# A four-stage transformer kernel with new operation places, a two-halves small network and fewer scaling steps

## What was changed

- Small network: the two samples of a tile lie on the lower and upper 64 partitions, with 32 columns. The second layer becomes two products with zero-padded weights.
- Last network: one power of a four-wide operand gives 1/sqrt(v+eps) and 1/sqrt((1+eps)v+eps^2), which is the scale of both normalisations. The chain of five small VectorE steps and a second power is gone, and h3 is made ahead of y3.
- Route: x1 and the rms scale are made with fewer VectorE operations.
- High slot halves: ScalarE makes all four; VectorE made two of them.
- ORDER and STEPS_AT have new places.

```diff
-ORDER = [("first", 0), ("first", 1), ("first", 2), ("first", 3), ("first", 4), ("second", 0, 0), ("second", 0, 1), ("second", 0, 2),
-         ("second", 0, 3), ("first", 5), ("first", 6), ("first", 7), ("first", 8), ("first", 9), ("second", 1, 0), ("second", 1, 1),
+ORDER = [("first", 0), ("first", 1), ("first", 2), ("first", 3), ("first", 4), ("first", 5), ("second", 0, 0), ("second", 0, 1),
+         ("second", 0, 2), ("first", 6), ("first", 7), ("second", 0, 3), ("first", 8), ("first", 9), ("second", 1, 0), ("second", 1, 1),
...
 STEPS_AT = {
-    "pe": {"attend": (0, 1, 3, 4, 11, 14, 21, 21, 21, 25, 27, 27, 29, 31, 32), "feed": (4, 5, 18), "turn": (0,),
-           "route": (5, 12, 18, 20, 20, 27, 28, 28), "later_consts": (9, 17), "first_route": (8, 8, 15, 17, 17, 27, 28, 30),
-           "first_consts": (4, 10, 10), "last_attend": (0, 6, 11, 13, 13, 13, 13, 13, 13, 28, 28, 29, 29, 32, 32),
-           "last_feed": (9, 23, 32)},
-    "dve": {"attend": (0, 0, 0, 2, 3, 3, 9, 14, 14, 15, 22, 22, 22, 23, 26, 28, 32), "feed": (0, 1, 16), "turn": (1,),
-            "route": (1, 5, 6, 10, 18, 19, 19, 19, 22, 22, 27, 29), "later_consts": (9, 17), "split_later": (8, 8),
-            "last_attend": (0, 5, 6, 6, 6, 14, 14, 21, 21, 21, 25, 25, 25, 25, 25, 25, 32), "last_feed": (1, 24, 32)},
-    "act": {"attend": (0, 1, 4, 16, 16, 20, 20, 20, 23, 24, 24, 29, 32), "feed": (6, 8), "turn": (2,),
-            "route": (2, 11, 17, 20, 21, 23, 23, 26, 29, 30), "later_consts": (9, 17), "split_later": (8, 8),
+    "pe": {"attend": (0, 1, 3, 4, 9, 12, 21, 21, 22, 26, 27, 27, 29, 31, 32), "feed": (3, 5, 13), "turn": (0,),
+           "route": (6, 11, 18, 20, 21, 28, 32, 32), "later_consts": (9, 17), "first_route": (8, 8, 15, 17, 17, 27, 28, 30),
+           "first_consts": (4, 10, 10), "last_attend": (1, 1, 1, 1, 1, 1, 1, 5, 5, 13, 13, 13, 16, 16, 21),
+           "last_feed": (4, 10, 22)},
+    "dve": {"attend": (0, 0, 0, 1, 5, 11, 11, 13, 14, 15, 22, 22, 22, 25, 27, 29, 32), "feed": (0, 0, 13), "turn": (0,),
+            "route": (0, 1, 6, 8, 14, 20, 20, 20, 21, 22, 29, 32, 32), "later_consts": (9, 17), "split_later": (8, 8),
+            "split_first": (20, 26), "last_attend": (1, 1, 1, 3, 3, 3, 3, 3, 3, 4, 10, 20, 20, 20, 20, 21, 22),
+            "last_feed": (8, 9, 25)},
+    "act": {"attend": (0, 1, 4, 10, 11, 19, 20, 21, 23, 23, 24, 28, 31), "feed": (4, 4), "turn": (3,),
+            "route": (3, 16, 16, 20, 20, 21, 21, 32, 32, 32), "later_consts": (9, 17), "split_later": (8, 8),
-            "last_attend": (0, 0, 0, 4, 6, 10, 14, 20, 31, 31, 31, 31, 32), "last_feed": (31, 32)},
-    "pool": {"attend": (0, 26, 29), "feed": (0, 0), "turn": (1, 22), "route": (0, 5), "later_consts": (9, 17),
-             "first_route": (3, 8), "first_consts": (4,), "last_attend": (9, 15, 32), "last_feed": (6, 16)},
+            "last_attend": (1, 4, 7, 8, 8, 8, 8, 20, 21, 21, 21, 21, 24), "last_feed": (21, 29)},
+    "pool": {"attend": (0, 20, 32), "feed": (2,), "turn": (5, 27), "route": (2, 10), "later_consts": (9, 17),
+             "first_route": (3, 8), "first_consts": (4,), "last_attend": (2, 23, 26), "last_feed": (20,)},
...
-        m2_rows = ctx.enter_context(nc.sbuf_tensor("m2_rows", [MH, MH], fp32))
-        m2T = ctx.enter_context(nc.sbuf_tensor("m2T", [MH, MH], fp32))
-        m3_wide = ctx.enter_context(nc.sbuf_tensor("m3_wide", [MH, 64], fp32))
+        m2_rows = ctx.enter_context(nc.sbuf_tensor("m2_rows", [MH, 2, MH], fp32))
+        m2_half = sb("m2_half", 2, MH)
+        m3_half = sb("m3_half", 2, 64)
...
-                pool.wait_ge(s["f_pow_asked"], nth(g, 2, 1))
-                pool.tensor_tensor(f_pow[:, :], f_pow_in[:, :], power[:, 0:T], ALU.pow).then_inc(s["f_pow_ready"], 1)
+                pool.wait_ge(s["f_pow_asked"], nth(g, 1, 1))
+                pool.tensor_tensor(f_pow[:, :], f_pow_in[:, :], power[:, :], ALU.pow).then_inc(s["f_pow_ready"], 1)
                 yield
 
             def feed(g):
-                pool.wait_ge(s["f_pow_asked"], nth(g, 2, 2))
-                pool.tensor_tensor(f_pow[:, :], f_pow_in[:, :], power[:, 0:T], ALU.pow).then_inc(s["f_pow_ready"], 1)
-                yield
...
-                        pe.wait_ge(s["slots_dve"], nth(g, T, T))
-                        pe.wait_ge(s["slots_act"], nth(g, T, T))
-                        pe.wait_ge(s["slots_lo_ready"], nth(g, 1, 1))
+                        pe.wait_ge(s["slots_lo_ready"], nth(g, T, T))
...
-                for par in range(2):
-                    for f, rows in enumerate((mean_rows[:, par, :, :], mx[:, :, :], var[:, :, :])):
-                        ins = pe.matmul(mix[0:MH, TH * par:TH * par + TH], m1_row[:, :] if f == 0 else m1_half[:, par, f, :],
-                                        rows, start=(f == 0), stop=(f == 2))
+                for f in range(3):
+                    for par in range(2):
+                        ins = pe.matmul(mix[MH * par:MH * par + MH, 0:TH], m1_row[:, :] if f == 0 else m1_half[:, par, f, :],
+                                        (mean_rows[:, par, :, :], mx[:, :, :], var[:, :, :])[f], start=(f == 0), stop=(f == 2))
                 ins.then_inc(s["hid1_up"], 1)
                 yield
                 plain_wait()
                 pe.wait_ge(s["hid1_ready"], nth(g, 1, 1))
-                pe.matmul(mix[0:MH, 128:128 + 2 * TH], m2T[:, :], h1[:, :], start=True, stop=True).then_inc(s["hid2_up"], 1)
+                for par in range(2):
+                    ins = pe.matmul(mix[MH * par:MH * par + MH, 128:128 + TH], m2_half[:, par, :], h1[:, :], start=True, stop=True)
+                ins.then_inc(s["hid2_up"], 1)
-                    ins = pe.matmul(mix[64 * par:64 * par + 64, 192:192 + TH], m3_wide[:, :], h2[:, TH * par:TH * par + TH],
-                                    start=True, stop=True)
+                    ins = pe.matmul(mix[64 * par:64 * par + 64, 192:192 + TH], m3_half[:, par, :], h2[:, :], start=True, stop=True)
...
-                    act.wait_ge(s["slots_up"], nth(g, 2 * T, 2 * j + 2))
-                    act.activation(slotsT_hi[:, :, 2 * j + 1, :], slot_banks[j][1].rearrange("p (e k) -> p e k", e=E),
-                                   ACT.Copy, scale=vecs[:, C_G1:C_G1 + 1]).then_inc(s["slots_act"], 1)
+                    for par in range(2):
+                        act.wait_ge(s["slots_up"], nth(g, 2 * T, 2 * j + par + 1))
+                        act.activation(slotsT_hi[:, :, 2 * j + par, :], slot_banks[j][par].rearrange("p (e k) -> p e k", e=E),
+                                       ACT.Copy, scale=vecs[:, C_G1:C_G1 + 1]).then_inc(s["slots_hi_ready"], 1)
-                act.activation(h1[:, :], mix[0:MH, 0:2 * TH], ACT.Gelu, bias=vecs[0:MH, C_M1:C_M1 + 1]).then_inc(s["hid1_ready"], 1)
+                act.activation(h1[:, :], mix[:, 0:TH], ACT.Gelu, bias=vecs[:, C_M1:C_M1 + 1]).then_inc(s["hid1_ready"], 1)
-                act.activation(h2[:, :], mix[0:MH, 128:128 + 2 * TH], ACT.Gelu, bias=vecs[0:MH, C_M2:C_M2 + 1]).then_inc(s["hid2_ready"], 1)
+                act.activation(h2[:, :], mix[:, 128:128 + TH], ACT.Gelu, bias=vecs[:, C_M2:C_M2 + 1]).then_inc(s["hid2_ready"], 1)
...
+                dve.wait_ge(s["r_up"], nth(g, 1, 1))
+                for j in range(T):
+                    ins = dve.scalar_tensor_tensor(y1[:, j, :], x_in[:, j, :], r_mv[:, j, 0:1], ra[0][:, 128 * j:128 * j + 128],
+                                                   ALU.subtract, ALU.mult)
+                link(ins)
+                yield
                 dve.wait_ge(s["r_pow_ready"], nth(g, 2, 1))
-                link(centred(y1, x_in, r_mv, r_pow))
-                dve.wait_ge(s["r_up"], nth(g, 1, 1))
-                link(dve.tensor_tensor(y1[:, :, :], y1[:, :, :], ra[0][:, 0:TOK].rearrange("p (j d) -> p j d", j=T), ALU.mult))
                 if before(g):
                     dve.wait_ge(s["x1b_ready"], nth(g, 1, 0))
-                dve.tensor_tensor(x1[:, :, :], x_in[:, :, :], y1[:, :, :], ALU.add).then_inc(s["x1_ready"], 1)
+                for j in range(T):
+                    ins = dve.scalar_tensor_tensor(x1[:, j, :], y1[:, j, :], r_pow[:, j:j + 1], x_in[:, j, :], ALU.mult, ALU.add)
+                ins.then_inc(s["x1_ready"], 1)
                 yield
                 dve.wait_ge(s["x1_ready"], nth(g, 1, 1))
                 moments(link, x1, r_stats, r_mv)
                 dve.tensor_scalar(r_pow_in[:, 0:T], r_mv[:, :, 1], EPS, None, ALU.add)
-                dve.tensor_scalar(r_pow_in[:, T:2 * T], r_mv[:, :, 1], float(D), None, ALU.mult).then_inc(s["r_pow_asked"], 1)
+                dve.tensor_scalar(r_pow_in[:, T:2 * T], r_mv[:, :, 1], 1e-36, None, ALU.max).then_inc(s["r_pow_asked"], 1)
                 yield
 
                 dve.wait_ge(s["r_pow_ready"], nth(g, 2, 2))
-                link(dve.tensor_tensor(r_small[:, 0, :], r_pow[:, 0:T], r_pow[:, T:2 * T], ALU.mult))
-                link(dve.tensor_scalar(r_small[:, 1, :], r_small[:, 0, :], 1e-12, None, ALU.max))
```

(92 more changed lines are left out.)

## What the kernel has to compute

```python
# x, ctx: (32, 64, 128) float32
x = x + decayed_scan(layernorm(x), ctx * ctx)          # r = 0.9 r + ctx^2, times layernorm(x)
# soft mixture: 8 experts of 64 slots, 128 -> 512 -> 128
xn = rmsnorm(layernorm(x)); logits = xn @ rmsnorm(slot_embeds)
slots = softmax(logits, over tokens) . xn
eo = gelu(slots @ w1 + b1) @ w2 + b2
x = x + softmax(logits, over slots) . eo
# attention, 16 heads of 8, each head's temperature from a small network
q, k, v = layernorm(x) @ Wq, ctx @ Wk, ctx @ Wv
feats = [mean(scores), mean of row maxima, mean variance of softmax(scores)]   # per sample and head
t = exp(clip(w3 @ gelu(w2 @ gelu(w1 @ feats + b1) + b2) + b3))                 # 3 -> 64 -> 64 -> 1
x = x + softmax(q k / (2 t)) v @ Wo + bo
# last network; the chain takes layernorm(x) as its input, and the network has one of its own
y = layernorm(x); h = layernorm(y) * g + b
x = x + y + 0.5 * (silu(h @ fc1 + c1) @ fc2 + c2)
```

## The kernel as it stood

| what | value |
|---|---|
| time, median of 3 | 497.66 us |
| time of the profiled execution, its span | 499.23 us, 497.1 us |
| TensorE (PE) busy | 439.5 us, 88% |
| VectorE (DVE) busy | 374.0 us, 75% |
| ScalarE (ACT) busy | 300.2 us, 60% |
| GpSimd (POOL) busy | 61.4 us, 12% |
| chain that ended last | PE 77%, DVE 12%, ACT 4% |

### Its profile

One profiled execution on the slowest core, in us unless ns is written; L12 is line 12 of the kernel. 1 busy time (PEld: TensorE's weight loads), 2 busy tenths in 40 slices (PEclk: granted clock), 3 DMA queues, 4 the chain that ended last, 5 costly groups with the idle time before them and its releaser, 6 DMA issues.

```text
span 497.1 us, 12120 instructions
## 1 busy us (share of the span) xinstructions
PE 439.5 (88%) x4762; PEld 366.8 (74%) x4762; DVE 374.0 (75%) x944; ACT 300.2 (60%) x564; POOL 61.4 (12%) x107
## 2 busy tenths in 40 slices
PE   2569989999999999999999999999999999884384
PEld 1238868878887897888888798789788888861263
DVE  5576667888898878978896889868895878448652
ACT  1426474686577837792886477773778288622551
POOL 3003001100310023001400041002300030002001
PEclk9978999999999999999998999899998999896578
DMA  3930000000001000100001000100000000000000
GB/s 109 328 118 12 12 2 1 23 1 3 1 3 33 1 1 0 32 0 0 0 0 32 0 0 0 32 0 0 2 12 1 3 2 1 12 1 0 1 2 21
DMA packets 15298, 9.99 MB, mean 20 GB/s; under 512 B 1014, under 2 KB 13856, under 8 KB 15264
## 3 DMA queue, kind: packets, MB, share of 16 engines
q1 hardware_dynamic: 15264, 9.51, 6.5%
HBM read 8.46 MB, written 1.05 MB: 19 GB/s over the span
## 4 chain that ended last, share of the span: by engine, by line
PE 77%; DVE 12%; ACT 4%; issue 3%; SPq 1%; POOL 1%; DMA 0%; ACTq 0%; DVEq 0%; POOLq 0%
PE pair L587 24%; PE hid L520 7%; PE hid L521 5%; PE hid L522 5%; PE at L690 3%; PE ra L609 3%; PE at L617 3%; PE mix L557 3%; PE at L772 2%; DVE sumD L1079 2%; PE ra L636 2%; PE mix L784 2%; DVE DT L1082 2%; PE ra L625 2%; PE at L721 2%
## 5 line engine op out<-in xcount | busy, mean ns | idle before, releaser
L821 ACT ACTIVATE hT<-hid,vecs 128x256 f32<-128x256 f32 x256 | 104.0, 478 | 83.9 <-PE hid L522 82.5
L587 PEld LDWEIGHTS pair<-w,hT 128*64 128x64 f32 x2048 | 117.6, 143 | 16.7 <-issue 11.7
L587 PE MATMUL pair<-w,hT 128*64 128x128 f32 x2048 | 128.5, 284 | 1.0 <-ACT hT L821 0.9
L520 PE MATMUL hid<-slotsT_hi,w_hi 128*128 128x256 f32 x256 | 83.0, 324 | 1.3 <-ACT hT L821 0.9
L521 PE MATMUL hid<-slotsT_lo,w_hi 128*128 128x256 f32 x256 | 72.6, 284 | 0.0
L522 PE MATMUL hid<-slotsT_hi,w_lo 128*128 128x256 f32 x256 | 72.4, 283 | 0.0
L520 PEld LDWEIGHTS hid<-slotsT_hi,w_hi 128*128 128x128 f32 x256 | 48.8, 191 | 12.7 <-ACT hT L821 9.9
L521 PEld LDWEIGHTS hid<-slotsT_lo,w_hi 128*128 128x128 f32 x256 | 49.2, 192 | 0.4
L522 PEld LDWEIGHTS hid<-slotsT_hi,w_lo 128*128 128x128 f32 x256 | 49.0, 191 | 0.0
L487 POOL TENSOR_TENSOR f_pow<-f_pow_in,power 128x2 f32<-128x2 f32 x8 | 5.7, 708 | 291.3 <-DVE f_pow_in L1214 291.3
L821 ACT ACT_TABLE_LOAD x22 | 28.2, 1283 | 0.4
(11 more groups left out here) (223 smaller groups left out, 855.5 us busy)
## 6 DMA issues: line engine op xcount, KB each, us to landing
exps<-in_L_ffn_w SPq DMA_DIRECT2D x4, 512.0 KB, 7.9
w<-in_L_ffn_w SPq DMA_DIRECT2D x4, 512.0 KB, 7.7
x_in<-in_x SPq DMA_DIRECT2D x8, 128.0 KB, 2.4
ctx_in<-in_ctx SPq DMA_DIRECT2D x8, 128.0 KB, 2.2
out<-res SPq DMA_DIRECT2D x8, 128.0 KB, 1.8
P<-in_L_ffn_fc_q SPq DMA_DIRECT2D x2, 256.0 KB, 4.3
P<-in_L_ffn_fc_scales SPq DMA_DIRECT2D x2, 256.0 KB, 5.0
PT<-in_L_ffn_slot_embeds SPq DMA_DIRECT2D x1, 256.0 KB, 3.0
```

Of the source, the lines that this page charges most:

```text
L520: pe.matmul(out, lhsT[0], rhs[0], start=True, stop=False)
L587: ins = pe.matmul(pair[64 * k:64 * k + 64, 128 * b:128 * b + 128], hT[:, p % 2, k, c, 64 * b:64 * b + 64], w2[:, 2 * p + k, c, :], start=( ...
L821: ins = act.activation(hT[:, e // 2 % 2, e % 2, c, :], hid[half][:, TOK * (c % 2):TOK * (c % 2) + TOK], ACT.Gelu, bias=vecs[:, C_B1 + HC * ...
```

## Timing with the edit

The edit saved 3.1% of the run time.

The changed kernel takes 482.98 us (median of 4 runs, 480.62 to 485.31) against 497.86 us for the kernel before on the same chip. The ratio is 0.969, 95% interval 0.965 to 0.972. The forecast was 488.5 us: the direction held, the gain was 14.9 us in place of 9.2.

A forecast was written before the change was run, and what follows sets the result against it. The prediction took TensorE to set the pace in the middle iterations. Savings of 4 + 2.7 + 1.7 + 0.5 = 9 us gave 488.7 us; likeliest case 488.5 us, range 482 to 495, with clock gains left outside the sum.

The forecast's parts named there:

- TensorE sets the pace in the middle: Middle iterations: TensorE busy for all but about 1.2 us of each, so removed VectorE and added ScalarE work is off the path.
- A piece between the second and third product of the small network: Middle iterations: a second-layer piece fills TensorE's second 0.49 us gap, saving 0.5 us in each of about 8, 4 us.
- Fewer gaps may end the falls of the clock: Some iterations: clock fell to 0.68 right behind two gaps, costing about 1.7 us; one gap fewer may save 0 to 7 us.
- At the end, y2 comes 2.7 us earlier: Iteration with the last attention: normalised expert sum no longer behind h3 and y3, 3.2 us after x2 instead of 5.9.
- In the last network, h3 comes 1.7 us earlier: Last feed: the last network's input ends at about 485.1 instead of 486.81, its power already made; 1.7 us saved.
- The beginning saves 0.5 us: First route: it loses three links of 0.2 us, about 0.5 us saved.
- The slower side: Iteration starts: TensorE waiting over 1.5 us for slots, seven times, would give about 500 us; chance of a slower kernel 0.07.

The follow-up runs named there:

- the rest alone: Kernel before with lighter route, one power for the last network and ScalarE making the high slot halves; old small network and old places: 493.6 us, ratio 0.991.

## Afterwards

### Why the forecast had the direction right and the size too small

**The main cause.** The kernel is 14.9 us faster (497.86 to 482.98 us), and most of it is the changed operations, not their places: with the operations changed and the old order kept it took 485.93 us where the kernel before took 498.87. In the profiled executions (497.1 and 481.0 us, 16.1 us apart) it lies as follows. Four falls of TensorE's clock between the middle iterations, 1.7 us each, are gone: 6.7 us. The seven middle iterations are 3.0 us shorter besides. The end is 7.2 us shorter, 1.5 us of it because sixteen products ran at full clock. The beginning is 0.8 us longer, with 1.4 us for a piece at half clock. So by an estimate from these rows the clock gave some 7 of the 16.1 us. Over all runs half the time at the lower clock level (1.2 of 2.4 GHz) has a median of 28.3 us before and 17.8 us after; that is only the most that the clock can have cost, since TensorE also waits in these stretches. Which of the operations kept the clock up is open.

**TensorE sets the pace in the middle; less VectorE work buys nothing there directly.** Right. VectorE lost 23 us of busy time and ScalarE gained 9, and an iteration without a fall went only from 52.7 to 52.1 us, which the small network's products explain (next step). No row shows the move of the slot halves to ScalarE gaining or costing anything there.

**A piece between the second and third product of the small network saves 0.5 us in each iteration, 4 us in all.** Half right: this step failed as it was put. The gap did go, but the temperature then comes later, and TensorE waits 0.36 us for P, the exponentials of the attention scores: 0.1 us is left of the 0.5, in seven iterations. The same move alone, in the kernel before, left the iterations at 52.8 us, with 0.45 us of waiting for P. What shortened the iteration in its place was the network on two halves: its first-layer group takes 0.54 us where it took 0.88. The forecast had counted no gain for that. It needed a new place, too: with the network alone changed, the iterations took 52.6 us, since the first Gelu then waited on ScalarE behind an activation of the experts, and TensorE's gap grew from 0.49 to 0.73 us. That the middle without its falls gained 3.0 us, near the 4 of the forecast, is therefore luck. In the changed kernel the place of the third product is worth more, as putting it back beside the second cost 5.9 us: both gaps return (0.48 and 0.60 us), and the products behind it, and the VectorE queue that they feed and in which the temperature stands, all come later, so that the wait for P grows as well, to 0.47 us.

**Fewer gaps may end the falls of the clock, 0 to 7 us, most of it left out of the sum.** This is the term that was mis-sized. All four falls went, 6.7 us. The reason given does not hold either: with both gaps in the middle of the changed kernel (0.48 and 0.60 us), or with the changed operations in the old places (0.72 and 0.47 us), no iteration of the profiled execution fell. In the kernel before, the first three of its seven iterations (at 107, 160 and 213 us) had the same two gaps as the last four and did not fall. What remains is a count: five kernels with the network on two halves show no fall in the middle of their profiled execution, three with the old network show four, two and none, the last with the third product moved. Each is a single execution, and a fall can come or go with the same work: behind the wait in the beginning of the new order the clock fell in one of three profiled kernels. The network alone brought 5.9 us and the rest alone 5.3, both together 12.9, with half the time at the lower clock at 24.3, 24.8 and 17.9 us. Which quality of the work holds the clock up was not settled. The page "TensorE: Matmul & The Clock Gate" of the Trainium skill, section "What's actually happening", says that the array is throttled by default and that activity releases it. The trace agrees as far as that each of the six falls in the middle (four in the kernel before, two in the one with all operations changed but the network) came right behind the two gaps; the same gaps stood in other iterations without one.

**At the end, y2 comes 2.7 us earlier.** Right, and 3.5 us in truth. The forecast gave y2 itself 1.2 us, as before; it took 0.60. Before, GpSimd was adding to other tensors in SBUF at the same time, and after, it was not. Of the 3.5 us, 1.7 come from the operations alone (4.2 us from x2 to y2 with old places, 5.9 before) and the rest from the places, which let h3 and y3 stand aside.

**In the last network, h3 comes 1.7 us earlier.** Right as far as it went. The stretch shrank by 3.1 us, because the steps that went saved 1.6 us, as forecast, and the products ahead of the result add ran at full clock in 2.05 us in place of 3.51. The whole end shrank by 7.2 us where the forecast had 4.4; the rest is the small network's first-layer group there, 1.46 us before and 0.86 after. Such an end is not firm: the same end with only the loop order of three products changed took 50.0 us at a clock of 0.69, against 47.1 us at 0.78.

**The beginning saves 0.5 us.** Not so in the profiled execution of the changed kernel: 0.8 us were lost. The operations alone saved 2.3 us (73.7 us to the first output product against 76.0), but the new ORDER puts the first eo behind the 5 us of constants on VectorE. TensorE waited 2.4 us for it and then ran one piece at half clock, 5.13 us for 3.71. The wait belongs to the order; the half clock does not, as two kernels with the same beginning waited as long and ran the piece in 3.71 us. Their beginnings took 75.4 and 75.0 us, so the 0.5 us may well be there in other executions; against the operations in the old order at least 1.3 us are lost in these three executions.

**The slower side: TensorE waits over 1.5 us for the slots that four ScalarE passes make at the iteration's end.** No such wait stands in TensorE's list for the middle iterations of the changed kernel; in five of them (130 to 380 us) it holds only the first Gelu of the small network (2.4 us) and P (1.9 us).

### What to carry to other kernels

Where TensorE bounds a stretch, price its clock first, by pieces of the same work at either level (5.38 and 3.71 us here), and look at more than one execution; span x (1 - granted clock) is an upper bound, which went from 28.3 to 17.8 us here, while the rows bear out some 7 us. A shorter step is a gain only if what waits for it is next in its own queue (here the Gelu behind an activation of the experts). A filled gap is a gain only if nothing that ends last hangs on the step that was put off; follow the chain behind it (here temperature, exponent, transposition) before counting the gap. And look at the beginning by itself when places move, since it alone carries the preparation work.

### What the runs showed of the hardware

A VectorE tensor_scalar of 128x128 with input and output in SBUF takes 0.34 us, and up to 0.88 us while GpSimd adds in SBUF. Kernel before, GpSimd in the stretch in which VectorE made y2, two such instructions from 450.18 to 451.32 us:

```profile
449.44 0.73 POOL L497 TENSOR_TENSOR acc<-x,y 128x256 f32<-128x256 f32 x1 [0.19 <-DVE wait_pad L1231]
450.25 0.72 POOL L499 TENSOR_TENSOR acc<-acc,fb_half 128x256 f32<-128x256 f32 x1
```

With the changed operations in old places the adds again fell on y2, and it took 1.32 us for the two; in the changed kernel GpSimd is idle there and it took 0.60. The Trainium skill, page "SBUF — State Buffer", section "SBUF: two separate sides", says that the two engines share a port pair as an exclusive lock, for a VectorE operation in a mode with two ports or with two inputs in SBUF: whichever starts first has it for its whole instruction, and the other waits. The trace agrees with such a wait: the longer of the two took 0.884 us, from 450.18 to 451.06, just past the end of the second add at 450.97. That add started 0.07 us behind it, though, so the rows do not settle which of them had the pair first.

In the small network's first layer, products whose results lie on different halves of the partitions overlap, even when issued one half after the other: the twelve rows of this group took 0.88 us with all results on one half, 0.67 with the halves in turn and 0.54 alternately. The Trainium skill, page "TensorE: Matmul & The Clock Gate", section "Packing small matmuls — row/col tiling", describes such products running concurrently in one array; the rows agree.

Each of the six falls of the clock in the middle, in two kernels, lasted about 3.5 us and cost 1.7 us in pieces that fill TensorE.
